# A fused RWKV and mixture-of-experts layer on one core: the first tiles' z, statistics, turns and copies are placed anew

## The chip, the cores and the metric

One core of a Trainium2 chip runs the whole kernel. The metric is device time in microseconds (us) of one execution, the median of several; lower is better. The engines are TensorE (PE; its weight loads are PEld), VectorE (DVE), ScalarE (ACT), GpSimd (POOL) and SyncE (SP, which here only issues DMAs). Each has its own queue and works it off in order; they wait for one another by semaphores.

## The reference

Input x is 16 sequences of 512 tokens with 128 features, all float32. Cut to what matters:

```python
x = L0_attn_x
x = x + rwkv_block(_layernorm(x, axis=-1), ...)
x = x + moe(_layernorm(x, axis=-1), ...)

def rwkv_block(x, ...):
    tm = time_mix(layernorm(x, ln1), ...)
    x = x + tm
    return x + channel_mix(layernorm(x, ln2), ...)

def time_mix(xn, ...):
    r = sigmoid(xn @ Wr.T); w = -exp(xn @ Ww.T); k = xn @ Wk.T; v = xn @ Wv.T
    ewk, decay = exp(w + k), exp(time_decay)
    # along the sequence: num = decay*num + ewk*v; den = decay*den + ewk
    return (r * num / (den + 1e-8)) @ Wo.T

def channel_mix(xn, ...):
    return sigmoid(xn @ Wrec.T) * (square(relu(xn @ Wkey.T)) @ Wval.T)

def moe(hidden, ...):     # 16 experts, top 1, and a shared expert of width 512
    return shared(hidden) + expert_of_largest_logit(hidden)
```

## The kernel before

A tile is one sequence: 512 tokens as four groups of 128. There are 16 tiles (t). The work on one tile runs through many rounds, and in a round each engine does one step of tile n, another of tile n − 1, and so on; `one_round(n)` of each engine spells this order out by hand, and `for t in at(b)` means the step of tile n − b. After the rounds come a sorted phase (tokens ordered by expert, one expert product for each slot of 128 tokens) and late parts of the shared expert, which aren't touched here.

The path of a tile, with the names that the profile shows:

- SP loads x into one of four buffers (line 370). The buffer of tile t takes tile t + 4, once GpSimd has made `xa`, the sum of x and a (line 1560).
- VectorE takes the statistics of x (`stA`, `mvA`), GpSimd turns them into factors (`smA`, with a power for the root), ScalarE writes `xn1tok`, TensorE turns it (`T1`, four 128x128 transposes, line 421), ScalarE copies it to `xn1T`.
- Four products (Ww, Wk, Wr, Wv; lines 595, 714, 602, 609) give the banks of w, k, r and v. ScalarE makes `ew`, then VectorE `z` = k − ew (line 1335, written into `ew`), ScalarE `e` = exp(z), VectorE `den` by a scan (line 1370), `ev` = e·v (line 1378), `q` = den·(1 + exp(−r)) (line 1383), four reciprocals of q (lines 1390, 1399, 1404, 1406), and between them `num` by a scan (line 1402).
- GpSimd multiplies num by the reciprocals, group by group, into q (lines 1604 to 1610); TensorE multiplies each group by Wo (lines 723 to 734).
- VectorE adds the result to the normed x, giving `a` (line 1343), takes its statistics (`stC`, `mvC`); GpSimd makes `smC` from the variance, first a small operation and then a power (lines 1529, 1531); VectorE writes `an` (line 1162); TensorE turns it (`T2`, line 421, into bank 7); ScalarE copies it to `xn2T` (line 908).
- Four key products (lines 521, 526, 531, 547), the gate product (line 535), squares on ScalarE (`k2`), the value products (line 427).
- VectorE joins values, gate and `xa` into the row of h and takes its statistics; GpSimd and ScalarE normalise it to `h`, and TensorE turns that (line 421, "ident,h"). Router and shared expert follow.

In the first rounds TensorE also multiplies the identity by itself (`warm`, line 458); the results are not used. There are 16 of these at the start, 4 behind each of the first two turns, 8 before the turn of tile 1 and 5 before the products of tile 2.

A bank of PSUM holds 128 rows of 512 float32. Bank 1 (`SMALL`) is used for router logits and ranks, from the round in which tile 0 has its h.

The functions that the change touches, as they were:

## Time and profile before

| | |
|---|---|
| time, median of 3 runs | 489.78 us (489.19 to 490.18) |
| profiled execution, its time | 489.62 us |
| profiled execution, its span (first to last instruction) | 487.6 us |
| TensorE busy | 474.3 us, 97% of the span |
| VectorE busy | 371.0 us, 76% |
| ScalarE busy | 323.7 us, 66% |
| GpSimd busy | 352.2 us, 72% |
| granted TensorE clock, mean | 0.998 of full |

The span is shorter than the time by what lies around it. A row of the timeline gives the start and the duration in us, the engine, the line of the kernel, the operation, what it writes and from what, its shape and how many there are; in brackets, how long the engine had been idle before it and what ended that. A float32 product shows as two records, so x10 means five products. Busy shares of TensorE rest on modelled ends.

### The profile page before, as it was taken

To read this page: it belongs to the slowest core of one execution; us is meant where nothing else is said; L and a number is where in the kernel's file an instruction comes from. 1 tells how busy PE (TensorE), PEld (TensorE's weight loads), DVE (VectorE), ACT (ScalarE), POOL (GpSimd) and SP (SyncE) were. 2 spreads that over 40 slices of the span, in tenths; PEclk is the share of its full clock that TensorE was granted. 3 is DMA by queue.
4 is the path that set the end of the run, shared out by engine and by line. 5 is a ranking of instruction groups with operands and counts; after the bars stand their busy time and mean duration, and the time that the engine had idled before them with its cause. 6 is when DMAs were issued, how large, how long until landed. Compare 5 with 4: busy or idle time off the path is not lost.

```text
span 487.6 us, 10435 instructions
## 1 busy us (share of the span) xinstructions
PE 474.3 (97%) x3079; PEld 385.7 (79%) x3079; DVE 371.0 (76%) x1056; ACT 323.7 (66%) x623; POOL 352.2 (72%) x573
## 2 busy tenths in 40 slices
PE   8998999999999999999999999999999999999995
PEld 7655777868777778686777867888799999999994
DVE  7889899899999999997899989837444555545535
ACT  2766887978978879777687886554265565555521
POOL 6665688898888888986788877777326676667760
PEclk9999999999999999999999999999999999999999
DMA  7007001101101011010101001111378854542028
GB/s 237 2 2 280 24 13 54 55 13 65 34 34 65 23 46 51 16 65 23 46 23 44 34 11 45 39 43 40 105 200 231 236 159 133 148 132 78 30 62 285
DMA packets 33032, 39.33 MB, mean 81 GB/s; under 512 B 4914, under 2 KB 29114, under 8 KB 32721
## 3 DMA queue, kind: packets, MB, share of 16 engines
q1 hardware_dynamic: 26640, 24.98, 17.7%
q0 software_dynamic: 5760, 13.16, 7.7%
q8 instruction: 26, 0.43, 0.4%
q10 hardware_dynamic: 576, 0.52, 0.3%
q14 instruction: 30, 0.24, 0.2%
HBM read 21.69 MB, written 17.93 MB: 81 GB/s over the span
## 4 chain that ended last, share of the span: by engine, by line
PE 82%; DVE 5%; POOL 4%; issue 4%; ACT 2%; DMA 1%; SPq 0%; POOLq 0%; DVEq 0%; ACTq 0%
PE bank L434 20%; PE bank L427 10%; PE bank L451 6%; PE bank L442 4%; PE bank L421 4%; PE bank L842 4%; PE bank L843 4%; PE bank L835 4%; PE bank L535 3%; PE bank L547 2%; PE bank L531 2%; PE bank L526 2%; PE bank L521 2%; PE bank L595 2%; PE bank L714 2%
## 5 line engine op out<-in xcount | busy, mean ns | idle before, releaser
L434 PE MATMUL bank<-hT,wm 128*128 128x256 f32 x512 | 124.7, 383 | 0.6 <-ACT kr L949 0.6
L434 PEld LDWEIGHTS bank<-hT,wm 128*128 128x128 f32 x512 | 92.2, 191 | 18.5 <-issue 8.3
L1569 POOL DMA_INDIRECT sorted_rows<-rows,posi x64 | 72.1, 1126 | 19.6 <-issue 16.9
L1653 POOL DMA_INDIRECT out<-shared x55 | 53.2, 967 | 37.2 <-DVE shared L1483 21.5
L427 PEld LDWEIGHTS bank<-wm,k 128*128 128x128 f32 x512 | 61.6, 192 | 7.3 <-issue 5.9
L427 PE MATMUL bank<-wm,k 128*128 128x128 f32 x512 | 62.2, 276 | 0.0
L1125 ACT ACTIVATE er<-bank 128x256 f32<-128x256 f32 x40 | 15.3, 383 | 44.3 <-PE bank L843 43.6
L1491 DVE TENSOR_TENSOR e<-er,bank 128x256 f32<-128x256 f32 x40 | 16.8, 421 | 23.0 <-ACT er L1125 20.2
L451 PE MATMUL bank<-wm,actA 128*128 128x128 f32 x240 | 33.0, 280 | 0.0
L985 ACT ACTIVATE h<-rows,smE 128x128 f32<-128x128 f32 x64 | 26.3, 482 | 7.1 <-POOL smE L1545 7.1
L1653 POOL DMA_INDIRECT out<-rows x24 | 23.1, 964 | 10.8 <-DVE rows L1483 5.1
L451 PEld LDWEIGHTS bank<-wm,actA 128*128 128x128 f32 x240 | 29.1, 192 | 0.2 <-issue 0.2
L1615 POOL TENSOR_SCALAR shared<-shared,smA 128x128 f32<-128x128 f32 x64 | 27.6, 442 | 0.0
L1593 POOL TENSOR_TENSOR smA<-smA,half 128x8 f32<-128x8 f32 x15 | 26.3, 1752 | 1.3
L914 ACT ACTIVATE xn1tok<-shared,smA 128x128 f32<-128x128 f32 x61 | 25.0, 481 | 2.8 <-POOL smA L1585 2.8
L1555 POOL TENSOR_SCALAR rows<-h,sc 128x128 f32<-128x128 f32 x64 | 25.4, 412 | 1.6
L1483 DVE TENSOR_TENSOR shared<-bank,shared 128x256 f32<-128x256 f32 x28 | 11.8, 423 | 17.0 <-PE bank L835 17.0
L908 ACT ACTIVATE xn2T<-bank,vec 128x512 f32<-128x512 f32 x16 | 12.5, 778 | 16.0 <-PE bank L421 16.0
L535 PEld LDWEIGHTS bank<-wm,xn2T 128*128 128x128 f32 x128 | 16.8, 192 | 7.6 <-issue 7.6
L1560 POOL TENSOR_TENSOR xa<-shared,a 128x512 f32<-128x512 f32 x16 | 20.4, 1275 | 0.0
L1162 DVE TENSOR_SCALAR an<-a,mvC,smC 128x128 f32<-128x128 f32 x64 | 18.6, 386 | 1.8 <-POOL smC L1531 1.8
L1370 DVE TENSOR_TENSOR_SCAN den<-decay,e 128x512 f32<-128x512 f32 x16 | 19.4, 1211 | 0.7 <-ACT e L1049 0.7
(256 smaller groups left out, 1286.8 us busy)
## 6 DMA issues: line engine op xcount, KB each, us to landing
shared<-sorted_rows SPq DMA_DIRECT2D x56, 128.5 KB, 3.0
shared<-x SPq DMA_DIRECT2D x16, 256.0 KB, 2.8
rows<-sorted_rows SPq DMA_DIRECT2D x24, 128.5 KB, 2.9
wexp<-w_exp SPq DMA_DIRECT2D x2, 1536.0 KB, 8.6
sorted_rows<-filler SPq DMA_DIRECT2D x17, 128.5 KB
shared<-out SPq DMA_DIRECT2D x6, 256.0 KB, 5.5
out<-shared SPq DMA_DIRECT2D x12, 128.0 KB, 2.7
sorted_rows<-rows,posi POOLq DMA_INDIRECT x64
```

Source lines behind the costliest of these rows:

```text
L427: ins = mm(grp(acc, g), grp(lhs, g), W(name, f), start=(f == 0 and g == 0), stop=(f == F // P - 1), skip_group_check=True)
L434: ins = mm(dst[:, j * HALF:(j + 1) * HALF], W(name, 2 * pair_ + j), src[:, half * HALF:(half + 1) * HALF], start=True, stop=True)
L451: ins = mm(grp(acc, 2 * half + g), lhs[:, at_:at_ + P], W("down", 2 * pair_ + j), start=(pair_ == 0 and j == 0 and g == 0), stop=(pair_ == ...
L535: ins = mm(grp(REC_B, g), grp(xn2T[t % 2], g), W("Wrec"), start=True, stop=True)
L914: ins = af(grp(xn1tok[t % 2], g), grp(xin[t % XR], g), ACT.Identity, bias=smA[t % 3][:, 5, g:g + 1], scale=smA[t % 3][:, 4, g:g + 1])
L985: ins = af(grp(h[t % 2], g), base_of(t)[:, g, :], ACT.Identity, bias=smE[t % 3][:, 3, g:g + 1], scale=smE[t % 3][:, 1, g:g + 1])
L1555: ins = g_.tensor_scalar(rows[t % 3][:, g, 0:D], grp(h[t % 2], g), sc[t % 2][:, g:g + 1], 1.0, ALU.mult, ALU.mult)
L1560: g_.tensor_tensor(xa[t % 3][:, :], xin[t % XR][:, :], a[t % 2][:, :], ALU.add).then_inc(s["xa"], 1)
L1569: g_.indirect_dma_start(sorted_ap, bass.IndirectOffsetOnAxis(posi[t % 3][:, g:g + 1].bitcast(U32), 0), rows[t % 3][:, g, :], None).then_in ...
L1593: g_.tensor_tensor(sm[:, 3:5, :], sm[:, 1:3, :], half8[:, :, :], ALU.pow).then_inc(s["pA"], 1)
L1615: ins = g_.tensor_scalar(grp(xn0[t % 4], g), grp(xin[t % XR], g), smA[t % 3][:, 0, g:g + 1], smA[t % 3][:, 3, g:g + 1], ALU.add, ALU.mult)
L1653: g_.indirect_dma_start(out, bass.IndirectOffsetOnAxis(xr[k % RING][:, j, D:D + 1].bitcast(U32), 0), xr[k % RING][:, j, D + 1:ROW], None, ...
```

## The change

It does the following, all for the first tiles except where said.

- `stats_of_x` of tiles 2 and 3 is done before the rounds start; tile 4's is done in the round that it was in, now ahead of `an` of tile 1. SP loads x of tile 3 ahead of the key weights.
- The constants `decay`, `rev` and `place` are made at other places of VectorE's queue.
- z of tile 1 moves behind the statistics of a of tile 0, and with it ScalarE's e of tile 1 behind its w of tile 2.
- For tiles 0 and 1, VectorE adds the epsilon to the variance of a itself (`smC`), and makes the product of num and the last reciprocal (group 2) itself.
- For tiles 0 and 1, `T2` is turned in two halves into two banks (7 and 1), copied in halves, and the first key product is made in halves.
- For all tiles, the products of GpSimd and of Wo go in the order of groups 1, 3, 0, 2 instead of 1, 0, 3, 2 and 0, 1, 3, 2.
- The sum `xa` of tiles 0 and 1 is made ahead of the products of the next tile.
- The five filler products before the products of tile 2 go, and the turn of x of tile 2 stands behind Wo of tile 0, ahead of the r and v products of tile 1.

```diff
-        EARLY_STATS = 3
-        WARM_FIRST, WARM_BEFORE, WARM_BEHIND = 16, (8, 5), 4
+        EARLY_STATS, IN_HALVES = 4, 2
+        WARM_FIRST, WARM_BEFORE, WARM_BEHIND = 16, 8, 4
+        def T2_of(t, half):
+            return SMALL if t < IN_HALVES and half else T2_B
...
             load_x(2)
+            load_x(3)
             sp.dma_start(wm[:, cut:cut2], w_main[:, cut:cut2]).then_inc(s["w_in1"], 16)
-            load_x(3)
...
+                if t < IN_HALVES:
+                    mm(KE_BANK[0][:, 0:HALF], W("Wkey", 0), xn2T[t % 2][:, 0:HALF], start=True, stop=True)
+                    wait(pe, "xn2T", t)
+                    mm(KE_BANK[0][:, HALF:T], W("Wkey", 0), xn2T[t % 2][:, HALF:T], start=True, stop=True).then_inc(s["K0"], 1)
...
                 for t in at(1):
+                    if t == 1:
+                        turn_x(t + 1)
                     if t not in (2, 3):
                         r_product(t)
...
                     if t == 0:
-                        turn_x(t + 2)
-                        warm(WARM_BEFORE[1])
                         w_product(t + 2)
                         r_product(t + 2)
-                    wait(pe, "an", t)
                     wait(pe, "a", t)
-                    transposes(T2_B, an[t % 2], "T2")
+                    for half in range(2):
+                        wait(pe, "an", t, half + 1)
+                        for g in range(2 * half, 2 * half + 2):
+                            ins = nc.tensor.transpose(grp(T2_of(t, half), g), grp(an[t % 2], g), ident[:, :])
+                        ins.then_inc(s["T2"], 1)
...
+                if t < IN_HALVES:
+                    for half in range(2):
+                        wait(act_e, "T2", t, half + 1)
+                        af(xn2T[t % 2][:, half * HALF:(half + 1) * HALF], T2_of(t, half)[:, half * HALF:(half + 1) * HALF], ACT.Identity,
+                           bias=V("b2"), scale=V("g2")).then_inc(s["xn2T"], 1)
...
                 for t in at(2):
-                    wait(dve, "Kp", t)
-                    wait(dve, "ew", t)
-                    v.tensor_tensor(ew[t % 2][:, :], K_B[:, :], ew[t % 2][:, :], ALU.subtract).then_inc(s["z"], 1)
+                    if t != 1:
+                        k_less_w(t)
+                    if t == 0:
+                        rev_const()
+                    if t == 3:
+                        place_const()
...
+                    if t < IN_HALVES:
+                        wait(dve, "agC", t, 2)
+                        v.tensor_scalar(smC[t % 3][:, 0, :], mvC[t % 3][:, :, 1], 1.0, LN_EPS, ALU.mult, ALU.add).then_inc(s["agC"], 1)
...
+                for t in at(2):
+                    if t == 1:
+                        k_less_w(t)
                 for t in at(3):
                     norm_a(t)
...
+                    if t < 2:
+                        wait(dve, "num", t)
+                        wait(dve, "rq2", t)
+                        v.tensor_tensor(grp(q[t % 2], 2), grp(num[t % 2], 2), grp(q[t % 2], 2), ALU.mult).then_inc(s["p2"], 1)
...
             half_tile()
+            decay_const()
+            stats_of_x(2)
             consts()
-            more_consts()
-            for t in range(2, EARLY_STATS):
-                stats_of_x(t)
+            stats_of_x(3)
...
+                for t in at(2):
+                    if t in (3, 4):
+                        sum_a(t - 3)
...
                 for t in at(5):
-                    sum_a(t)
+                    if t >= 2:
+                        sum_a(t)
```

How the queues stand in the program. On TensorE, from the last Wo product of tile 0 to the keys of tile 0 (an is turned at line 421 before, at line 778 now); before:

```order
L734 MATMUL bank7<-wm,q0 128x128
L602 MATMUL bank4<-xn1T1,wm 128x512
L609 MATMUL bank5<-xn1T1,wm 128x512
L421 MATMUL bank6<-ident,xn1tok0 128x128 x4
L458 MATMUL bank0<-ident 128x128 x5
L595 MATMUL bank2<-xn1T0,wm 128x512
L602 MATMUL bank4<-xn1T0,wm 128x512
L421 MATMUL bank7<-ident,an0 128x128 x4
L521 MATMUL bank2<-xn2T0,wm 128x512
```

and now:

```order
L743 MATMUL bank7<-wm,q0 128x128
L425 MATMUL bank6<-ident,xn1tok0 128x128 x4
L611 MATMUL bank4<-xn1T1,wm 128x512
L618 MATMUL bank5<-xn1T1,wm 128x512
L604 MATMUL bank2<-xn1T0,wm 128x512
L611 MATMUL bank4<-xn1T0,wm 128x512
L778 MATMUL bank7<-ident,an0 128x128 x2
L778 MATMUL bank1<-ident,an0 128x128 x2
L526 MATMUL bank2<-xn2T0,wm 128x256
L528 MATMUL bank2<-xn2T0,wm 128x256
```

The turn of x of tile 2 (xn1tok0) has moved up, the five fillers (ident) are gone, and the turn of an and the first key are in two parts.

On VectorE, from the last reciprocal of tile 1 to ev of tile 2 (ew0 is z of tile 2, stA0 the statistics of x of tile 4); before:

```order
L1406 RECIPROCAL q1<-q1 128x128
L1335 TENSOR_TENSOR ew0<-bank3,ew0 128x512
L1343 TENSOR_TENSOR a1<-bank7,shared 128x512
L1152 BN_STATS stC1<-a1 128x6 x4
L1157 BN_AGGR mvC1<-stC1 128x2 x4
L1162 TENSOR_SCALAR an1<-a1,mvC1,smC1 128x128 x4
L1370 SCALAR_TENSOR_TENSOR den0<-decay,e0 128x512
L1152 BN_STATS stA0<-shared 128x6 x4
L1157 BN_AGGR mvA1<-stA0 128x2 x4
L1378 TENSOR_TENSOR ev0<-e0,bank5 128x512
```

and now:

```order
L1450 RECIPROCAL q1<-q1 128x128
L1454 TENSOR_TENSOR q1<-num1,q1 128x128
L1271 TENSOR_TENSOR ew0<-bank3,ew0 128x512
L1381 TENSOR_TENSOR a1<-bank7,shared 128x512
L1177 BN_STATS stC1<-a1 128x6 x4
L1182 BN_AGGR mvC1<-stC1 128x2 x4
L1394 TENSOR_SCALAR smC1<-mvC1 128x4
L1177 BN_STATS stA0<-shared 128x6 x4
L1182 BN_AGGR mvA1<-stA0 128x2 x4
L1187 TENSOR_SCALAR an1<-a1,mvC1,smC1 128x128 x4
L1414 SCALAR_TENSOR_TENSOR den0<-decay,e0 128x512
L1422 TENSOR_TENSOR ev0<-e0,bank5 128x512
```

A product and a small operation are new, and the statistics of x of tile 4 have passed an1 and the scan.

On GpSimd, from the factors of x of tile 3 (smA0) to the products of tile 1; before, with xa0 following behind them:

```order
L1595 TENSOR_TENSOR smA0<-smA0 128x4
L1535 COPY rows0<-id_all 128x4
L1604 TENSOR_TENSOR q1<-num1,q1 128x128
L1606 TENSOR_TENSOR q1<-num1,q1 128x128
L1608 TENSOR_TENSOR q1<-num1,q1 128x128
L1610 TENSOR_TENSOR q1<-num1,q1 128x128
L1615 TENSOR_SCALAR shared<-shared,smA2 128x128 x4
```

and now:

```order
L1643 TENSOR_TENSOR smA0<-smA0 128x4
L1608 TENSOR_TENSOR xa0<-shared,a0 128x512
L1583 COPY rows0<-id_all 128x4
L1655 TENSOR_TENSOR q1<-num1,q1 128x128
L1656 TENSOR_TENSOR q1<-num1,q1 128x128
L1658 TENSOR_TENSOR q1<-num1,q1 128x128
L1666 TENSOR_SCALAR shared<-shared,smA2 128x128 x4
```

The sum xa0 stands ahead of the products, and one of the four products is gone from this queue.

## Rows read from the trace of the kernel before

**Rows 1.** The page's first part: each engine's busy us, share of the span, instructions.

```profile
...
PE 474.3 (97%) x3079; PEld 385.7 (79%) x3079; DVE 371.0 (76%) x1056; ACT 323.7 (66%) x623; POOL 352.2 (72%) x573
...
```

**Rows 2.** Busy us by stretches: the stretch, then each engine, TensorE's clock, DMA.

```profile
...
20.00:40.00 20.00, 18.48 (x102) 12.66 (x101) 16.74 (x48) 13.65 (x26) 11.88 (x25) 1.00 0.15 51
40.00:60.00 20.00, 18.89 (x102) 13.04 (x103) 18.37 (x57) 15.61 (x30) 13.45 (x25) 1.00 0.34 136
60.00:300.00 240.00, 239.40 (x1481) 180.79 (x1480) 219.99 (x641) 193.72 (x345) 202.09 (x352) 1.00 0.12 38
...
```

**Rows 3.** TensorE's waits, 0 to 75 us: for what, us in total, times, longest.

```profile
...
PE bank L521 <- ACT xn2T L908: 1.4, 2, 0.9
...
PE bank L421 <- ACT h L985: 0.9, 1, 0.9
...
PE bank L421 <- DVE an L1162: 0.3, 1, 0.3
```

**Rows 4.** The timeline of all engines, tile 0 from the last reciprocal to the first key.

```profile
...
19.06 0.90 DVE L1406 RECIPROCAL q<-q 128x128 f32<-128x128 f32 x1
...
20.05 0.46 POOL L1610 TENSOR_TENSOR q<-num,q 128x128 f32<-128x128 f32 x1
...
21.09 0.69 DVE L1343 TENSOR_TENSOR a<-bank,shared 128x512 f32<-128x512 f32 x1 [0.59 <-PE bank L734]
...
22.72 0.38 DVE L1157 BATCH_NORM_AGGREGATE mvC<-stC 128x2 f32<-128x6 f32 x4
...
23.05 1.28 PE L458 MATMUL bank<-ident 128*128 128x128 f32 x10
...
23.47 1.01 POOL L1531 TENSOR_TENSOR smC<-smC,half 128x4 f32<-128x4 f32 x1
...
24.16 1.04 PE L595 MATMUL bank<-xn1T,wm 128*128 128x512 f32 x2
...
24.51 1.11 DVE L1162 TENSOR_SCALAR an<-a,mvC,smC 128x128 f32<-128x128 f32 x4 [0.23 <-POOL smC L1531]
...
25.90 0.60 PE L421 MATMUL bank<-ident,an 128*128 128x128 f32 x4
...
26.59 0.77 ACT L908 ACTIVATE xn2T<-bank,vec 128x512 f32<-128x512 f32 x1
...
27.42 1.13 PE L521 MATMUL bank<-xn2T,wm 128*128 128x512 f32 x2 [0.92 <-ACT xn2T L908]
...
```

**Rows 5.** The timeline, tile 1 from the last reciprocal, to the turn of h.

```profile
...
31.57 0.89 DVE L1406 RECIPROCAL q<-q 128x128 f32<-128x128 f32 x1
...
33.38 0.39 PE L734 MATMUL bank<-wm,q 128*128 128x128 f32 x2
...
33.80 0.69 DVE L1343 TENSOR_TENSOR a<-bank,shared 128x512 f32<-128x512 f32 x1 [0.20 <-PE bank L734]
...
36.01 0.38 SPq L370 DMA_DIRECT2D shared<-x  x1
...
37.40 1.11 DVE L1162 TENSOR_SCALAR an<-a,mvC,smC 128x128 f32<-128x128 f32 x4 [1.59 <-POOL smC L1531]
...
39.57 0.84 DVE L1152 BATCH_NORM_STATS2 stA<-shared 128x6 f32<-128x128 f32 x4
...
40.74 0.65 DVE L1378 TENSOR_TENSOR ev<-e,bank 128x512 f32<-128x512 f32 x1
...
49.10 0.66 PE L421 MATMUL bank<-ident,h 128*128 128x128 f32 x4 [0.87 <-ACT h L985]
...
```

**Rows 6.** The page's groups of instructions: count, then busy us, mean ns, idle before.

```profile
...
L1125 ACT ACTIVATE er<-bank 128x256 f32<-128x256 f32 x40 | 15.3, 383 | 44.3 <-PE bank L843 43.6
L1491 DVE TENSOR_TENSOR e<-er,bank 128x256 f32<-128x256 f32 x40 | 16.8, 421 | 23.0 <-ACT er L1125 20.2
...
L1560 POOL TENSOR_TENSOR xa<-shared,a 128x512 f32<-128x512 f32 x16 | 20.4, 1275 | 0.0
...
```

**Rows 7.** Line 1383, all executions: duration in ns, least, median and most.

```profile
...
L1383 DVE SCALAR_TENSOR_TENSOR q<-den,er x16: 677/683/685, 14.7 to 296.6; 128x512 f32<-128x512 f32 x16
...
```

More of the change, by code:

```diff
@@ L514, in keys @@
             def keys(t):
-                wait(pe, "xn2T", t)
+                wait(pe, "xn2T", t, 1 if t < IN_HALVES else 2)
                 if t == 0:
@@ L520, in keys @@
                 wait(pe, "ew", t + 1 if t else 2)
-                mm(KE_BANK[0][:, :], W("Wkey", 0), xn2T[t % 2][:, :], start=True, stop=True).then_inc(s["K0"], 1)
+                if t < IN_HALVES:
+                    mm(KE_BANK[0][:, 0:HALF], W("Wkey", 0), xn2T[t % 2][:, 0:HALF], start=True, stop=True)
+                    wait(pe, "xn2T", t)
+                    mm(KE_BANK[0][:, HALF:T], W("Wkey", 0), xn2T[t % 2][:, HALF:T], start=True, stop=True).then_inc(s["K0"], 1)
+                else:
+                    mm(KE_BANK[0][:, :], W("Wkey", 0), xn2T[t % 2][:, :], start=True, stop=True).then_inc(s["K0"], 1)
                 wait(pe, "xn2T", t)
@@ L720, in one_round @@
                 for t in at(2):
-                    wait(pe, "p0", t)
+                    wait(pe, "p1", t)
                     wait(pe, "xn2T", t - 1)
-                    mm(grp(TM_B, 0), grp(q[t % 2], 0), W("Wo"), start=True, stop=True)
-                    wait(pe, "p1", t)
                     mm(grp(TM_B, 1), grp(q[t % 2], 1), W("Wo"), start=True, stop=True)
@@ L727, in one_round @@
                     mm(grp(TM_B, 3), grp(q[t % 2], 3), W("Wo"), start=True, stop=True)
+                    wait(pe, "p0", t)
+                    mm(grp(TM_B, 0), grp(q[t % 2], 0), W("Wo"), start=True, stop=True)
                 for t in at(5, B_TILES):
@@ L906, in copy_a @@
             def copy_a(t):
-                wait(act_e, "T2", t)
-                af(xn2T[t % 2][:, :], T2_B[:, :], ACT.Identity, bias=V("b2"), scale=V("g2")).then_inc(s["xn2T"], 1)
+                if t < IN_HALVES:
[3 more added lines that the diff above has]
+                           bias=V("b2"), scale=V("g2")).then_inc(s["xn2T"], 1)
+                else:
+                    wait(act_e, "T2", t)
+                    af(xn2T[t % 2][:, :], T2_B[:, :], ACT.Identity, bias=V("b2"), scale=V("g2")).then_inc(s["xn2T"], 2)
             def norm_x(t):
@@ L925, in exp_r, with exp_z @@
                 af(er[t % 2][:, :], R_B[:, :], ACT.Exp, scale=-1.0).then_inc(s["er1"], 1)
+            def exp_z(t):
+                wait(act_e, "z", t)
+                af(e[t % 2][:, :], ew[t % 2][:, :], ACT.Exp).then_inc(s["e"], 1)
             def one_more(t):
@@ L1047, in one_round @@
                 for t in at(2):
-                    wait(act_e, "z", t)
-                    af(e[t % 2][:, :], ew[t % 2][:, :], ACT.Exp).then_inc(s["e"], 1)
+                    if t != 1:
+                        exp_z(t)
                 for t in at(4):
@@ L1052, in one_round @@
                 for t in at(2):
+                    if t == 1:
+                        copy_x(t + 1)
                     if t != 2:
@@ L1153, in bn_stats_of, with bn_aggr_of @@
                 ins.then_inc(s[done], 1)
-            def bn_aggr_of(mv, st, done):
+            def bn_aggr_of(mv, st, done, count=1):
                 for g in range(G):
                     ins = v.bn_aggr(mv[:, g, :], st[:, g, :])
-                ins.then_inc(s[done], 1)
+                ins.then_inc(s[done], count)
             def normed(dst, src, mv, rs, done):
@@ L1162, in normed @@
                     ins = v.tensor_scalar(grp(dst, g), src(g), mv[:, g, 0:1], rs[:, g:g + 1], ALU.subtract, ALU.mult)
-                ins.then_inc(s[done], 1)
+                    if g % 2:
+                        ins.then_inc(s[done], 1)
             def consts():
@@ L1236, in stats_of_x, with k_less_w @@
                 bn_aggr_of(mvA[t % 3], stA[t % 2], "agA")
+            def k_less_w(t):
+                wait(dve, "Kp", t)
+                wait(dve, "ew", t)
+                v.tensor_tensor(ew[t % 2][:, :], K_B[:, :], ew[t % 2][:, :], ALU.subtract).then_inc(s["z"], 1)
             def first_variance():
```

34 lines of the change are left out of this document (21 added, 13 removed).

## The prediction, made before the changed kernel ran

> **What bounds the kernel now.** I read the busy times first. TensorE is busy for 474.3 of 487.6 us [rows 1], and the table by stretches says where the rest lies: it is busy for 18.48 of 20 us from 20 on, for 18.89 of the next 20, and then for 239.40 of 240, up to 300 [rows 2]. So from about 60 us on nothing but TensorE sets the pace, and its order of work there is left alone. Whatever it reaches 60 us earlier by, it should also end earlier by; a change that touches the first four tiles is worth that much and no more. The table of TensorE's waits names what it stands for in the first 75 us: 1.4 us for xn2T before the first keys of tiles 0 and 1 (0.9 the longer), 0.9 us for h before the first turn of h, 0.3 us for an [rows 3]. Small waits are not the whole story, since five filler products stand in front of one of them and hide a part. I therefore followed the first two tiles through the timeline [rows 4, 5]: a, its statistics, an, the turn T2, the copy, the first key. There VectorE is the engine that everybody waits for.
>
> The profiled execution took 489.62 us for a span of 487.6, so 2.0 us lie around the span. The median is 489.78, 0.16 more. A gain is taken off both.
>
> **The change, part by part.**
>
> *The last product of the gated output, tiles 0 and 1.* VectorE's last reciprocal of tile 0 ends at 19.06 + 0.90 = 19.96, GpSimd's product of that group at 20.05 + 0.46 = 20.51, and a begins at 21.09, 0.58 later [rows 4]. Now VectorE makes this product itself. No row has a product of 128 columns on VectorE; one of 256 takes 0.42 [rows 6], so it costs 0.21 to 0.42, and I take 0.29, nearer to the half. It ends at 20.29, and a begins at 20.87: 0.22 earlier (0.09 to 0.3).
>
> The product reads two operands from SBUF, as VectorE's q from den and er does: that took 677 to 685 ns in all sixteen executions [rows 7], with GpSimd busy for 72% of the span [rows 1]. Whatever GpSimd did beside it, VectorE lost nothing. The Trainium skill (SBUF — State Buffer, section "SBUF: two separate sides") says that the two share a port pair as an exclusive lock that whoever starts first keeps for a whole instruction. By that rule VectorE's new product could wait for a GpSimd instruction that reads SBUF, one like its product of 0.46 us [rows 4], at each of two tiles, and the gain below would be up to 0.9 us smaller: 488.8. The sixteen executions don't show it, and the sum is made without it.
>
> *From a to an, tile 0.* This took 24.51 − 21.09 = 3.42 us. Between the end of the mean and variance (22.72 + 0.38 = 23.10) and GpSimd's power at 23.47 lie 0.37 us for one small GpSimd operation and its handovers [rows 4]. That operation is now VectorE's. It can gain between nothing and 0.37; I take 0.08, since a handover stays. The statistics of x for tile 3, which stood in VectorE's queue here, go to the start, and z of tile 1 takes their place while GpSimd raises to the power. It is a pass over 512 columns like that of a, 0.69 us [rows 4], in the 1.41 us from 23.10 to 24.51: hidden. an begins at 24.51 − 0.22 − 0.08 = 24.2.
>
> *Halves.* All of an took 1.11 us and ended at 25.62; the turn began at 25.90, the copy at 26.59 and took 0.77, the first key began at 27.42 [rows 4]. TensorE reached the turn that late because of the five fillers at 23.05, after which the next product stood at 24.16: they cost 1.11 us and are gone. It now reaches the turn at about 24.8 and finds the first half of an at 24.2 + 0.56 + a handover = 24.8, the second at 25.35. A half copy lies between 0.38 (256 columns without scale and bias, [rows 6]) and 0.77; I take 0.57. Half a turn needs about half of the 0.69 us from turn to copy. So the copies end at 24.8 + 0.37 + 0.57 = 25.75 and, from the second bank, at about 26.3, and the second half of the first key begins at 26.4. It then has half the columns to go: key 0 is done 1.4 us earlier than now.
>
> *What takes most of that back.* The next thing that TensorE wants is the gated output of tile 1, and that is VectorE's chain: two scans, two passes and four reciprocals without a gap, from the end of an (25.62) to 31.57 + 0.89 = 32.46 [rows 4, 5]. It starts 0.3 earlier and gets the product (0.29 and a handover) at its end, so 32.5; z of tile 2 follows, some 0.65, and then a of tile 1 at 33.15 to 33.2 instead of 33.80. Gain here: 0.6. TensorE's last Wo product starts at 32.55 instead of 33.38 [rows 5], and TensorE stands for some 0.8 us before it.
>
> *From there to the first turn of h.* From a to an was 37.40 − 33.80 = 3.6 us, with GpSimd on the sum of x and a when it was wanted. It becomes about 3.35, as on tile 0, plus 0.15 because the statistics of x of tile 4 (the 0.84 us of row 39.57 and their means, 1.2 in all) now stand in a gap of 1.1. an of tile 1 begins at 36.7: gain 0.7. Behind an came a scan (39.57 − 38.51, about 1.1 us), then those statistics, then ev at 40.74, 2.23 us after an's end [rows 5]. They could not come sooner: x of tile 4 is loaded into the buffer of tile 0, and SP issued that load at 36.01, when GpSimd had made the sum of x and a. That sum, 1.28 us [rows 6], now stands ahead of GpSimd's products of tile 1, behind the power of tile 0 (done at 24.2) and five small operations for x of tile 3: done at 27 to 29. The load had landed within 39.57 − 36.01 = 3.6 us, so it lands by 32.6, and is read at about 35.4. ev then comes 1.1 us behind an, at 36.7 + 1.11 + 1.1 = 38.9 instead of 40.74: gain 1.8. From ev to the turn of h it is 49.10 − 40.74 = 8.36 us through VectorE, GpSimd and ScalarE [rows 5], which the change leaves alone (the values of tile 0, which join it on the way, are done by TensorE before): the turn begins at 47.3 instead of 49.10.
>
> Does TensorE get there in time? From its last Wo product of tile 1 to that turn it took 49.10 − 33.38 = 15.72 us, of which 0.3 + 0.5 + 0.9 were waits [rows 3], so 14.0 of work. 32.55 + 14.0 = 46.6; I allow 0.4 for a copy on ScalarE that comes late. It still arrives before h. So h decides, and the gain is **1.8 us**.
>
> *Edits that I cost at nothing.* The load of x of tile 3 passes that of the key weights: these come later by one load of x, and are first wanted at 26. The statistics of that x now stand ahead of z of tile 0 on VectorE, 1.2 us as for tile 4; the constants for ranks and places, and the statistics' own place, leave the same queue. If that doesn't balance, the first scan is late by the difference, a few tenths. The constants go into VectorE's waits for e of tile 0 and for Wo of tile 2; they are a few small instructions, and four such take 0.38 [rows 4], so about 0.4 each if the waits were gone. The new order of Wo products (groups 1, 3, 0, 2) holds for all tiles; from 60 us on TensorE has next to no wait. The sum of x and a is hidden in GpSimd's wait for num of tile 1; if that were gone, the products would be late by up to its 1.28.
>
> **The rivals.**
>
> *VectorE keeps most of it.* If the second tile gains its 0.6 to 0.75 us but the statistics of x of tile 4 don't leave the path (the product or the small operation is dearer than I think, the gap doesn't hold them), h comes only 0.75 earlier: 488.9. For it: VectorE is full in this stretch. Against: a gap of 1.1 holds all but 0.1 of the statistics' 1.2.
>
> *More than that.* TensorE loses 2.6 us in its named waits [rows 3] and 1.1 to fillers, 3.7 in all. Less the 0.8 that it waits anew, 2.9 could be won if h's way grew shorter too: 486.7.
>
> *Slower: x of tile 4 lands late.* The statistics of x of tile 4 now stand ahead of an of tile 1 on VectorE, and the load for them hangs on one GpSimd sum. If that sum were not made early, the load would land as now, at 39.5 at the latest; behind 1.2 us of statistics an would begin near 40.8, and ev at 43.0 instead of 40.74: up to 2.3 us slower, 491.9. It decides from a landing at 40.74 − 1.1 − 1.11 − 1.2 = 37.3 on; I expect 32.6 at the latest.
>
> *Slower: TensorE's clock falls.* The granted clock is 1.00 in each of these stretches [rows 2], the 2.4 GHz level, through waits of up to 0.9 us [rows 3]. The new waits are no longer than those. If it fell to 1.2 GHz from 20 to 30 us, the work of 10 us would take 20: with the gain lost too, up to 499. The Trainium skill (TensorE: Matmul & The Clock Gate, "What's actually happening") says that the low level is the default and that activity releases it, so taking fillers out speaks for this rival; no row of this trace shows a fall in the first 60 us.
>
> **How the numbers follow.** Forecast (gain of 1.0 to 2.7): 0.72; 489.62 − 1.8 = 487.8 by the profiled execution and 489.78 − 1.8 = 488.0 by the median, so **487.9**. More than 2.7: 0.03. VectorE keeps it (0 to 1.0): 0.17. x late: 0.04. Clock: 0.04. For the range: below, a gain of 2.7, 486.9; above, the first rival and 0.3 for the spread of the runs shown, 489.2. About 0.2% (1.0 us) is what a measurement of this kernel can tell from no change, so the limit is 488.8. Faster 0.75, same 0.17, slower 0.08.
>
> **What would show it.** Right: the turn of h near 47.3, the second half of the first key near 26.4, a of tile 1 near 33.2, ev of tile 2 near 38.9, and TensorE waiting for VectorE's product at Wo of tile 1. Wrong: x of tile 4 as the releaser of VectorE, a turn of h that waits past 48.3, waits of TensorE beyond 60 us that are not there now, or a granted clock under 1.00 between 20 and 60 us.

## The result: 0.24% slower, and the profile after

The changed kernel took 490.68 us (median of 22 runs, 489.36 to 492.19) beside 489.75 us of the kernel before on the same chip: a ratio of 1.0024, with a 95% interval of 1.0016 to 1.0031. I had forecast 487.9, faster. Its profiled execution took 490.40 us for a span of 488.7 (before: 489.62 for 487.6).

The page's first part for the changed kernel answers to [rows 1]. TensorE is 0.7 us less busy, VectorE 1.4 us busier.

```profile
...
PE 473.6 (97%) x3073; PEld 384.1 (79%) x3073; DVE 372.4 (76%) x1060; ACT 324.0 (66%) x625; POOL 351.4 (72%) x569
...
```

TensorE's waits from 0 to 75 us (for what, us in total, times, longest) answer to [rows 3]. The wait for the copy xn2T fell from 1.4 to 0.2, as intended. The wait for h grew from 0.9 to 1.6:

```profile
...
PE bank L425 <- ACT h L1007: 1.6, 1, 1.6
...
PE bank L732 <- POOL q L1655: 0.5, 1, 0.5
PE bank L743 <- DVE q L1454: 0.4, 2, 0.2
PE bank L778 <- DVE an L1187: 0.3, 1, 0.3
...
PE bank L526 <- ACT xn2T L922: 0.2, 1, 0.2
```

The timeline (start, us, engine, line, operation) answers to [rows 4, 5]. Look at the two pairs of xa on POOL and q on DVE:

```profile
...
19.77 0.29 DVE L1454 TENSOR_TENSOR q<-num,q 128x128 f32<-128x128 f32 x1
...
20.64 0.69 DVE L1381 TENSOR_TENSOR a<-bank,shared 128x512 f32<-128x512 f32 x1 [0.58 <-PE bank L743]
...
24.05 1.12 DVE L1187 TENSOR_SCALAR an<-a,mvC,smC 128x128 f32<-128x128 f32 x4 [0.59 <-POOL smC L1675]
...
26.40 0.62 PE L528 MATMUL bank<-xn2T,wm 128*128 128x256 f32 x2
26.66 1.27 POOL L1608 TENSOR_TENSOR xa<-shared,a 128x512 f32<-128x512 f32 x1
26.79 1.68 DVE L1427 SCALAR_TENSOR_TENSOR q<-den,er 128x512 f32<-128x512 f32 x1
...
```

```profile
...
33.98 0.69 DVE L1381 TENSOR_TENSOR a<-bank,shared 128x512 f32<-128x512 f32 x1
...
36.02 0.17 DVE L1394 TENSOR_SCALAR smC<-mvC 128x4 f32<-128x4 f32 x1
...
36.71 1.02 POOL L1675 TENSOR_TENSOR smC<-smC,half 128x4 f32<-128x4 f32 x1 [2.14 <-DVE smC L1394]
...
37.77 1.11 DVE L1187 TENSOR_SCALAR an<-a,mvC,smC 128x128 f32<-128x128 f32 x4 [0.38 <-POOL smC L1675]
...
39.93 0.66 DVE L1422 TENSOR_TENSOR ev<-e,bank 128x512 f32<-128x512 f32 x1
...
40.38 1.27 POOL L1608 TENSOR_TENSOR xa<-shared,a 128x512 f32<-128x512 f32 x1
40.51 1.69 DVE L1427 SCALAR_TENSOR_TENSOR q<-den,er 128x512 f32<-128x512 f32 x1
...
```

```profile
...
49.30 0.66 PE L425 MATMUL bank<-ident,h 128*128 128x128 f32 x4 [1.56 <-ACT h L1007]
...
```

The sum of x and a, which I had called hidden, now runs beside VectorE's q of the next tile. There q takes 1.68 and 1.69 us instead of 0.68 [rows 7], and ends 0.54 us after the sum: 26.79 + 1.68 = 28.47 against 26.66 + 1.27 = 27.93, and the second time 42.20 against 41.65. All that follows on VectorE comes 1.0 us later, then 1.0 more; ev of tile 2 gains 0.8 instead of 1.8, and the turn of h comes at 49.30 instead of 47.3.

The last microseconds also differ. From the end of VectorE's last sum to the end of the span (I call this the tail) it was 483.89 + 0.41 = 484.30 to 487.6, 3.3 us; now it is 484.13 to 488.7, 4.6. First the kernel before, the timeline:

```profile
...
483.34 1.89 ACTq L352 DMA_DIRECT2D out<-shared  x4
483.89 0.41 DVE L1467 TENSOR_TENSOR shared<-shared,bank 128x256 f32<-128x256 f32 x1
```

Then the changed kernel, the same view:

```profile
...
483.16 3.19 ACTq L356 DMA_DIRECT2D out<-shared  x4
483.71 0.42 DVE L1515 TENSOR_TENSOR shared<-shared,bank 128x256 f32<-128x256 f32 x1
```

ScalarE's queue needs 3.19 us instead of 1.89 to issue the last four stores. The list of DMA queues of the changed kernel from 479 to 490 us (queue and kind: packets, MB, share) has a row of queue 8 that the kernel before does not have in that stretch:

```profile
...
q8 instruction: 1, 0.02, 0.6%
...
```

That is a load of instructions, 16 KB in one packet, at 484.35 us, in the middle of the last stores. The kernel before has its last one on that queue at 473 us. The changed kernel also has one on queue 14 in this stretch (0.01 MB, at 489.8 us); kernels with a short tail have that one too, so it is left aside. I took the collision first and came to this tail only when removing the collision paid less than it should.

### The profile page after: what moved, and what is told of

The parts are those of the page before. It is cut to its first block, busy times and chain, and to the rows that moved or that the text cites. A ratio compares the mean times of both kernels' runs of the same rounds, so it can differ in the third digit from the quotient of the medians.

```text
span 488.7 us, 10444 instructions
## 1 busy us (share of the span) xinstructions
PE 473.6 (97%) x3073; PEld 384.1 (79%) x3073; DVE 372.4 (76%) x1060; ACT 324.0 (66%) x625; POOL 351.4 (72%) x569
## 4 chain that ended last, share of the span: by engine, by line
PE 75%; DVE 7%; issue 5%; POOL 5%; DMA 4%; ACT 2%; SPq 0%; DVEq 0%; POOLq 0%; ACTq 0%
PE bank L438 17%; PE bank L431 9%; PE bank L455 6%; PE bank L854 3%; PE bank L855 3%; PE bank L847 3%; PE bank L446 3%; PE bank L544 3%; PE bank L556 2%; PE bank L535 2%; PE bank L540 2%; PE bank L530 2%; PE bank L425 2%; PE bank L618 2%; PE bank L723 2%
## 5 line engine op out<-in xcount | busy, mean ns | idle before, releaser
L438 PEld LDWEIGHTS bank<-hT,wm 128*128 128x128 f32 x512 | 92.2, 190 | 18.4 <-issue 8.1
L1641 POOL TENSOR_TENSOR smA<-smA,half 128x8 f32<-128x8 f32 x15 | 24.9, 1659 | 1.2
L926 ACT ACTIVATE xn2T<-bank,vec 128x512 f32<-128x512 f32 x14 | 10.9, 778 | 15.5 <-PE bank L778 15.5
```

Of the source, the lines that this page charges most:

```text
L438: ins = mm(dst[:, j * HALF:(j + 1) * HALF], W(name, 2 * pair_ + j), src[:, half * HALF:(half + 1) * HALF], start=True, stop=True)
L1641: g_.tensor_tensor(sm[:, 3:5, :], sm[:, 1:3, :], half8[:, :, :], ALU.pow).then_inc(s["pA"], 1)
```

## Experiments

A time on the chip varies from run to run by more than most steps here, so for steps I count in each trace from the start of q of tile 0 to the turn of h: 49.10 − 14.74 = 34.36 us before, 49.30 − 14.46 = 34.84 after. In the first 14 us, where the change moved statistics and constants, the two families of kernels can't be told apart: q of tile 0 starts at 14.20 to 14.74 in three traces with the old order there and at 14.41 to 14.98 in eleven with the new one.

Ratios are to the kernel before on the same chip in the same job, with the 95% interval.

### What stretches q

**The sum behind q.**

```
+                        wait(gp, "q", t - 2)
                         sum_a(t - 3)
```

> The changed kernel with one thing moved: GpSimd makes the sums of x and a of tiles 0 and 1 only after VectorE's pass q of the next tile has ended, so beside the reciprocals. Theory (VectorE's q, with two operands in SBUF, waits for the whole of a GpSimd instruction that reads SBUF, and in the changed kernel it met the sum twice): both q come back to 0.68 us from 1.68 and 1.69; a of tile 1 begins near 33.0 instead of 33.98, ev of tile 2 near 38.0 instead of 39.93, the turn of h between 47.3 and 47.7 instead of 49.30; 1.5 to 2.0 us under the changed kernel, 0.5 to 1.1 us under the kernel before. Rival (something else that came with the change stretches q, such as the load of the expert weights that starts there, or a ScalarE pass beside it): both q stay at 1.5 to 1.7 us and the time stays at 490.7. Rival 2 (VectorE pays for the sum wherever it runs): the reciprocals beside it stretch by about 1 us and the time stays.

Measured: 488.48 us, ratio 0.9990 (0.9981 to 0.9999). The timeline:

```profile
...
27.04 0.68 DVE L1427 SCALAR_TENSOR_TENSOR q<-den,er 128x512 f32<-128x512 f32 x1
27.80 1.26 POOL L1608 TENSOR_TENSOR xa<-shared,a 128x512 f32<-128x512 f32 x1 [0.84 <-DVE q L1427]
...
39.42 0.68 DVE L1427 SCALAR_TENSOR_TENSOR q<-den,er 128x512 f32<-128x512 f32 x1
...
40.17 1.27 POOL L1608 TENSOR_TENSOR xa<-shared,a 128x512 f32<-128x512 f32 x1 [0.62 <-DVE q L1427]
...
40.73 1.26 DVE L1336 SCALAR_TENSOR_TENSOR rows<-rv,xa 128x512 f32<-128x512 f32 x1
...
```

Both q are back to 0.68, both rivals fall. In the changed kernel the load of the expert weights was issued at 28.37, when q had nearly ended, so it cannot have held q from 26.79 on; and the reciprocals beside the first sum take 0.95 and 0.89 here, 0.95 and 0.90 there. The turn of h comes at 47.77, 33.07 from q of tile 0: 1.77 less than in the changed kernel. It is still 0.5 later than forecast, and the last row shows why. The second sum now meets VectorE's next pass with two operands in SBUF (rv and xa of tile 0), which takes 1.26 instead of 0.69 and again ends 0.55 after the sum.

**The sum alone, on the kernel before.**

```
+                for t in at(2):
+                    if t in (3, 4):
+                        sum_a(t - 3)
...
-                    sum_a(t)
+                    if t >= 2:
+                        sum_a(t)
```

> The kernel before with one part of the change alone: the two sums of x and a at their new place. Theory: q of tiles 1 and 2 takes about 1.7 us instead of 0.68; GpSimd's power of tile 1 comes some 0.25 us earlier, since the sum no longer stands ahead of it; so the turn of h comes at 50.4 to 51.0 instead of 49.10 and the time is 1.2 to 2.0 us over the kernel before (491.0 to 491.8). If q does not meet the sum here (the other parts shift the two against each other), q keeps 0.68 and the time is that of before, or 0.25 less. Rival (the stretch belongs to another part of the change): q 0.68 although the sum runs beside it, time within 0.3 of before.

Measured: 490.20 us, ratio 1.0020 (1.0011 to 1.0029). The timeline has the first meeting without any other part of the change:

```profile
...
26.78 1.27 POOL L1560 TENSOR_TENSOR xa<-shared,a 128x512 f32<-128x512 f32 x1
26.92 1.67 DVE L1383 SCALAR_TENSOR_TENSOR q<-den,er 128x512 f32<-128x512 f32 x1
...
44.29 1.27 POOL L1560 TENSOR_TENSOR xa<-shared,a 128x512 f32<-128x512 f32 x1
...
```

The second did not come about: GpSimd reaches that sum behind the small statistics of tile 4, which are late in the old order, so it ran at 44.29, and q of tile 2 took 0.68. There is one stretch instead of the two that I expected, the turn of h comes 34.97 from q of tile 0, 0.6 later than before, and the time stays 0.8 us under the range that I had written down. This part by itself makes the kernel slower.

**The sum and the statistics back at their old places.** The sum as above, undone, and

```
-                    if t == EARLY_STATS:
-                        stats_of_x(t)
...
-                    if t > EARLY_STATS:
+                    if t >= EARLY_STATS:
```

> The changed kernel with the sums of x and a back at their old place, and the statistics of x of tile 4 with them (behind the first scan of tile 2, as before). Theory: q 0.68 twice; a of tile 1 near 33.0; GpSimd makes the sum ahead of the power of tile 1, so an of that tile begins near 37.0; the statistics stand between scan and ev again, ev of tile 2 near 40.1 instead of 40.74 in the kernel before; turn of h near 48.5; time 0.4 to 0.9 us under before, 1.3 to 1.9 under the changed kernel. Rival (the rest of the change gives nothing, the first tiles are bound by something else): turn of h at 49.1 or later and the time of before or above, 489.7 to 490.7.

Measured: 489.36 us, ratio 1.0005 (0.9996 to 1.0014), a miss: I expected 0.4 to 0.9 us under before. In the trace the steps are near what I wrote (q 0.68 twice, an of tile 1 at 37.29, ev of tile 2 at 40.63, the turn of h at 48.99, 34.01 from q of tile 0), so the rest gains 0.35 us there. The time does not show it. From VectorE's last sum to the end this kernel needs 489.1 − 484.3 = 4.8 us. This is where the tail became a suspect of its own. Counted from q of tile 0, ev of tile 2 comes at 25.65 here, at 24.14 with the sums behind q and at 26.00 before: of the 1.86 us that the whole change wins there once q is not held, 1.5 belong to the early sum and statistics.

**A pass with one operand in place of the sum.**

```
+                if t < 2:
+                    g_.tensor_scalar(xa[t % 3][:, :], a[t % 2][:, :], 1.0, 0.0, ALU.mult, ALU.add).then_inc(s["xa"], 1)
+                    return
```

> The changed kernel with the sums of x and a of tiles 0 and 1 replaced, at the same place, by a GpSimd pass that reads a alone (x is left out of the sum, for the time's sake; one operand in SBUF instead of two). Theory A (any GpSimd instruction that reads SBUF holds q off, as the Trainium skill, SBUF — State Buffer, section 'SBUF: two separate sides', has it): q ends 0.5 to 0.7 us after that pass, so it is still stretched, by as much as the pass lasts beyond q's start. Theory B (only two-operand instructions on both sides collide): both q take 0.68 us. Here one look: the durations in the trace decide, not the time.

The timeline:

```profile
...
26.63 0.63 POOL L1609 TENSOR_SCALAR xa<-a 128x512 f32<-128x512 f32 x1
26.75 1.04 DVE L1427 SCALAR_TENSOR_TENSOR q<-den,er 128x512 f32<-128x512 f32 x1
...
39.70 0.62 POOL L1609 TENSOR_SCALAR xa<-a 128x512 f32<-128x512 f32 x1
39.82 1.05 DVE L1427 SCALAR_TENSOR_TENSOR q<-den,er 128x512 f32<-128x512 f32 x1
...
```

q ends at 27.79, 0.53 after the pass (27.26), and the second time 0.55 after it. The pass is half as long, and q is held until the pass has ended, no longer. One operand on GpSimd's side is enough, so theory B falls. Theory A's "any GpSimd instruction" goes further than these traces (see below, on GpSimd's power).

**The sum in four pieces**, at the place that the change gave it (with three filler products, for the tail below):

```
-                g_.tensor_tensor(xa[t % 3][:, :], xin[t % XR][:, :], a[t % 2][:, :], ALU.add).then_inc(s["xa"], 1)
+                for g in range(G if t < 2 else 1):
+                    part = slice(g * P, (g + 1) * P) if t < 2 else slice(0, T)
+                    ins = g_.tensor_tensor(xa[t % 3][:, part], xin[t % XR][:, part], a[t % 2][:, part], ALU.add)
+                ins.then_inc(s["xa"], 1)
```

> The changed kernel with the three filler products (so without the late load), and the sums of x and a of tiles 0 and 1 left at the place that the change gave them, but made in four instructions of 128 columns instead of one of 512. Theory (VectorE waits for one whole GpSimd instruction, then takes its turn): q of tiles 1 and 2 is stretched by at most one piece, 0.46 us as GpSimd's product of that size, so it takes 0.7 to 1.2 us instead of 1.68; the sum ends later instead, by q's 0.5 to 0.7. The turn of h comes 0.9 to 1.8 us earlier than in the same kernel with whole sums, 487.4 to 488.6 us. Rival (GpSimd keeps the port until its queue is through): q about 1.7 us or more, and 489.2 us.

Measured: 486.87 us, ratio 0.9941 (0.9926 to 0.9956), the lowest ratio here, though its interval overlaps those of three others (0.9953, 0.9954 and 0.9964, in later sections). The timeline:

```profile
...
26.85 2.14 POOL L1610 TENSOR_TENSOR xa<-shared,a 128x128 f32<-128x128 f32 x4
26.98 0.87 DVE L1427 SCALAR_TENSOR_TENSOR q<-den,er 128x512 f32<-128x512 f32 x1
...
39.54 0.68 DVE L1427 SCALAR_TENSOR_TENSOR q<-den,er 128x512 f32<-128x512 f32 x1
39.63 2.64 POOL L1610 TENSOR_TENSOR xa<-shared,a 128x128 f32<-128x128 f32 x4
40.15 0.67 DVE L1332 SCALAR_TENSOR_TENSOR rv<-th,bank 128x512 f32<-128x512 f32 x1
...
40.85 0.69 DVE L1336 SCALAR_TENSOR_TENSOR rows<-rv,xa 128x512 f32<-128x512 f32 x1
...
```

q waits 0.19 at most. Neither rv, with one operand in PSUM, nor the pass of two SBUF operands behind it is held; that pass starts when a piece has 0.1 us to go. The wait goes to GpSimd: its four pieces take 2.14 and 2.64 us for some 1.8 (four of 0.45), the longest piece 0.95. VectorE waits for one instruction, not for the queue. The turn of h comes at 47.32, 32.68 from q of tile 0. With whole sums and the same three fillers (below) it is 34.87, so the pieces gain 2.2 us there, more than the 0.9 to 1.8 that I expected, and the time lies 0.5 us under my range. I had reckoned with a wait at both q; and the 0.37 us of the open point at the end are gone too.

### What lengthens the tail

The changed kernel's TensorE program is three products shorter: five fillers fewer, two half keys more. I counted TensorE's records in each trace (matmuls, weight loads and its sequencer's) and where the last 16 KB load falls among them. Each trace has 26 such loads on queue 8, in the mean 252 to 259 of TensorE's records apart; so I take them for loads of TensorE's instructions. In the kernel before, and in its variant with the sum alone (6684 records), it comes 125 records ahead of the last one, at 473 us. In the changed kernel and in its first three variants above (6672) it comes behind the last one. So I changed the number of fillers alone.

**Three fillers more, sums behind q**, and **three fewer, on the kernel before**:

```
-        WARM_FIRST, WARM_BEFORE, WARM_BEHIND = 16, 8, 4
+        WARM_FIRST, WARM_BEFORE, WARM_BEHIND = 16, 11, 4
```

```
-        WARM_FIRST, WARM_BEFORE, WARM_BEHIND = 16, (8, 5), 4
+        WARM_FIRST, WARM_BEFORE, WARM_BEHIND = 16, (5, 5), 4
```

> The kernel with the sums of x and a behind q (the first of these experiments), and three filler products more in front of the turn of x of tile 1, where TensorE waits 1.10 us. TensorE's program is then as long as in the kernel before (the changed kernel's is three products shorter). Theory T (the tail): in every kernel with the shorter program one load of TensorE's instructions, 16 KB, falls into the last stores, at 482 to 484 us, and the time from VectorE's last sum to the end is 4.6 to 5.2 us; in both with the longer one it comes some 11 us before TensorE ends, and that time is 3.3 us. So here the load comes back to about 469 to 470 us, the tail to 3.3 us, and the time falls by a further 1.0 to 1.5 us: 487.0 to 487.5 beside 489.2 of the kernel before. Rival (the tail follows the order of the stores, or chance): tail of 4.6 or more, time of that first experiment, 488.5, or 0.2 more.

> The kernel before with three of its eight filler products in front of the turn of x of tile 1 taken out, nothing else. Theory T: TensorE's program gets as short as the changed kernel's, the load of its instructions falls into the last stores, the tail grows from 3.3 to 4.6 us, and the kernel gets slower by 1.0 to 1.5 us (490.2 to 490.7 beside 489.2), although work is taken out and nothing else is moved. Rival (the fillers' only effect is the time they take, and TensorE waits for x there anyway): the time of before within 0.2.

Measured: 487.19 us, ratio 0.9954 (0.9941 to 0.9966) for the first, and 490.82 us, ratio 1.0039 (1.0026 to 1.0052) for the second, 0.1 us over its range. Dead products make one kernel 0.36% faster than it was without them (0.9990 above); fewer make the other 1.7 us slower. In the first the stores of the tail are issued quickly again:

```profile
...
481.51 1.89 ACTq L356 DMA_DIRECT2D out<-shared  x4
...
```

and in the second they are not, and the load is among them (timeline, and DMA queues from 479 to 490 us):

```profile
...
482.15 2.69 ACTq L352 DMA_DIRECT2D out<-shared  x4
...
```

```profile
...
q8 instruction: 1, 0.02, 0.6%
...
```

The profiled execution of the second was its fastest (489.21), with a tail of 4.1 us; the trace accounts for 0.8 of the 1.7 us, the rest is seen in the times only.

**The changed kernel, three fillers more.**

> The changed kernel with three filler products more in front of the turn of x of tile 1, the sums of x and a left where the change put them. Theory T: the load of instructions leaves the tail, time 1.0 to 1.5 us under the changed kernel, which itself is 0.24% over before: at 0.9990 to 1.0005 of the kernel before. What is then missing against the kernel with the sums behind q is what VectorE waits for GpSimd: 1.3 to 1.6 us. Rival: no change against the changed kernel, 1.0024 of before.

Measured: 489.27 us, ratio 1.0002 (0.9994 to 1.0011). Without the late load the change costs nothing and gains nothing: its gain and the two meetings cancel. (At the turn of h, 34.87 from q of tile 0, it is still 0.5 us behind the kernel before.)

**One filler more, two fillers more** (sums behind q; WARM_BEFORE 9 and 10):

> As the kernel with the sums behind q, with one filler product more in front of the turn of x of tile 1 (two fewer than in the kernel before, counted over the whole program). The question is how long TensorE's program has to be for the last load of its instructions to come before the end and not into the last stores. If the load hangs on a place that the two lengths lie on either side of, it comes either at 125 of TensorE's instructions before its last one, as in the kernels of the old length (then 487.0 to 487.5 us), or behind the last one, as in the shorter ones (then 488.3 to 488.7); nothing between. If the load comes the later the shorter the program is, it moves into the middle, some 4 us before the end.

> The same with two filler products more (one fewer than the old length). Same question: 125 instructions before TensorE's last one and 487.0 to 487.5 us, or behind it and 488.3 to 488.7 us; a place in between if the load moves with the length.

Measured: 488.65 us, ratio 0.9984 (0.9975 to 0.9993) with one, 487.30 us, ratio 0.9953 (0.9938 to 0.9968) with two. With one (6676 records) the load falls behind the last record, and the stores need 3.33 us; with two (6680) it falls 125 ahead of it, and they need 1.92. One product decides, and nothing lies between:

```profile
...
481.46 3.33 ACTq L356 DMA_DIRECT2D out<-shared  x4
482.01 0.41 DVE L1515 TENSOR_TENSOR shared<-shared,bank 128x256 f32<-128x256 f32 x1
```

```profile
...
481.08 1.92 ACTq L356 DMA_DIRECT2D out<-shared  x4
481.63 0.42 DVE L1515 TENSOR_TENSOR shared<-shared,bank 128x256 f32<-128x256 f32 x1
```

Over all fourteen traces the time from VectorE's last sum to the end is 3.2 to 3.7 us in the eight with 6680 records or more, and 4.1 to 5.2 in the six with fewer. That the load itself slows the stores is inferred from the two coming together in all fourteen; in one of the six (the pass with one operand) the stores are issued in 1.95 us, and the tail is 5.2 all the same.

### What the other parts are worth

Both start from the kernel with the sums behind q and three fillers more (0.9954). The product of group 2 back on GpSimd:

```
-                    if t < 2:
-                        wait(dve, "num", t)
-                        wait(dve, "rq2", t)
-                        v.tensor_tensor(grp(q[t % 2], 2), grp(num[t % 2], 2), grp(q[t % 2], 2), ALU.mult).then_inc(s["p2"], 1)
...
-                    if t >= 2:
+                    if True:
                         wait(gp, "rq2", t)
```

> As the first of these four (sums behind q, three fillers more), with the product of group 2 of the gated output back on GpSimd in tiles 0 and 1. The prediction had it at 0.22 us a tile on the way to a (0.09 to 0.3). If each tile's gain is carried to the turn of h: a of tile 0 0.2 later, a of tile 1 0.4 to 0.6 later, the turn of h 0.3 to 0.6 later, time 0.3 to 0.6 over the first of these four. Rival (VectorE is what the next tile waits for, and the 0.29 us that it no longer spends come back): a of tile 1 later by at most 0.2 and the time the same within 0.2.

Measured: 487.56 us, ratio 0.9970 (0.9958 to 0.9982). Counted from q of tile 0, a comes 0.12 later in tile 0 and 0.26 in tile 1, and the turn of h 0.28 later (33.35 against 33.07). That is just under the lower end of 0.3; the two times alone do not tell them apart.

The halves taken back (one bank, one copy, one first key; two fillers more keep the length):

```
-            return SMALL if t < IN_HALVES and half else T2_B
+            return T2_B
...
-                if t < IN_HALVES:
+                if False:
```

> The best kernel so far (sums behind q, TensorE's program as long as before) with the halves taken back in tiles 0 and 1: one bank, one copy of 512 columns, one first key of 512; two filler products more keep TensorE's program at its length. The prediction had the halves bring the first key of tile 0 1.4 us earlier and most of that taken back. Theory: TensorE waits for the copy again, 0.4 to 0.9 us at each first key, but VectorE and GpSimd set the turn of h; TensorE has 0.78 us of waiting at that turn and 0.4 at the output products to give, so the turn of h comes 0 to 0.4 us later and the time is 0 to 0.5 us over that kernel (487.2 to 487.7). Rival (TensorE's order is what decides): turn of h 0.8 us later or more, 488.0 and above.

Measured: 487.83 us, ratio 0.9964 (0.9950 to 0.9977). TensorE waits 1.4 us for the copies again, and 0.31 instead of 0.78 for h; the turn of h comes 33.08 from q of tile 0 against 33.07. TensorE had the time to give. At the turn of h the halves are worth nothing. The time is 0.1 us over my range, but the times do not tell the two kernels apart.

## Why the prediction was wrong

Its steps, counted from q of tile 0 (the predicted values less the 14.7 of [rows 7], exactly 14.74):

| | before | predicted | after | two fillers, sum behind q | three fillers, sum in pieces |
|---|---|---|---|---|---|
| a, tile 0 | 6.35 | 6.13 | 6.18 | 6.20 | 6.20 |
| an, tile 0 | 9.77 | 9.46 | 9.59 | 9.60 | 9.60 |
| a, tile 1 | 19.06 | 18.4 | 19.52 | 18.54 | 18.72 |
| an, tile 1 | 22.66 | 21.96 | 23.31 | 21.96 | 22.14 |
| ev, tile 2 | 26.00 | 24.16 | 25.47 | 24.14 | 24.33 |
| turn of h | 34.36 | 32.56 | 34.84 | 33.07 | 32.68 |

- **The failed step: the sum of x and a at no cost.** I listed it under the edits that cost nothing, "hidden in GpSimd's wait for num of tile 1". GpSimd was idle there; VectorE was not. Against the kernel with two fillers and the sum behind q, the changed kernel loses 0.98 us up to a of tile 1, and 1.0 at q of tile 2; 0.37 more at an of tile 1 stay open (below), and 0.57 come off, since the other kernel's second sum holds the pass behind rv.
- **Why I did not see it.** I read "Whatever GpSimd did beside it, VectorE lost nothing" out of sixteen equal durations [rows 7]. The busy share of GpSimd that I put beside it, 72% [rows 1], says nothing of these sixteen places. GpSimd did work at each of them, but on other things: twelve times on an indirect DMA (0.27 to 0.39 us of it left when q started), at tile 0 on its power over 8 columns (0.93 us left), at the other three on operations over 4 columns that were nearly over. It was never on a pass over 128 columns or more, so the row could not answer the question. Durations of a pass show what it costs beside a neighbour only if that neighbour was there; I should have looked at what ran on GpSimd at each start. The Trainium skill (SBUF — State Buffer, section "SBUF: two separate sides") states that a VectorE instruction with two inputs in SBUF and a GpSimd instruction that reads SBUF exclude each other for a whole instruction. The runs agree for GpSimd's passes over 128 and 512 columns: a wait to the end of a sum of 1.27 us, of a pass of 0.63, of one piece of the sum, and none for rv with one operand in PSUM. They do not bear it out for every GpSimd instruction that reads SBUF. In the changed kernel q of tile 0 starts 0.44 us into GpSimd's power over 8 columns, which has two operands in SBUF and 1.2 us to go, and takes 0.68 as ever (the timeline):

```profile
...
14.02 1.64 POOL L1641 TENSOR_TENSOR smA<-smA,half 128x8 f32<-128x8 f32 x1
14.46 0.68 DVE L1427 SCALAR_TENSOR_TENSOR q<-den,er 128x512 f32<-128x512 f32 x1
...
```

The same meeting leaves q at 0.68 or 0.69 in all the traces that have it. Why the power does not hold q where a pass of 0.63 us does, the runs do not show. I weighed the rule only for the new product. That product took 0.29 us, what I had taken; GpSimd waited instead: at each of the two tiles one of its four passes, started 0.04 us into the product, took 572 ns, where their median is 445.

- **The tail: a second failed step.** "Whatever it reaches 60 us earlier by, it should also end earlier by" holds for TensorE up to the turn of h of the last tile, near 334 us, but not for the kernel, which ends with the last store. I took five fillers out and counted only the time on TensorE. With the load of instructions in the last stores the changed kernel pays 0.22% (1.0024 against 1.0002), the one with the sums behind q 0.36%, the kernel before 0.39%: 1.1 to 1.9 us by the ratios, 0.8 to 1.7 by the medians.
- **What was right.** The product's price and a of tile 0; an of tile 0 within 0.15; the second half of the first key, at 11.94 from q of tile 0 against 11.66; the gain of 1.8 us at ev, most of it from the early statistics; the order of arrival, TensorE before h. With q not held, an of tile 1 and ev of tile 2 come within 0.03 us of the forecast. What is gained by the first turn of h is kept through the rounds, as I said: with two fillers and the sum behind q the first turn comes at 47.59 instead of 49.10, 1.51 us earlier, and the turn of tile 15 1.54 earlier (TensorE's timeline, the kernel before and then that one):

```profile
...
334.04 0.66 PE L421 MATMUL bank<-ident,h 128*128 128x128 f32 x4 [0.31 <-ACT h L985]
...
```

```profile
...
332.50 0.66 PE L425 MATMUL bank<-ident,h 128*128 128x128 f32 x4 [0.32 <-ACT h L1007]
...
```

- **Where luck comes in.** With q not held and the tail mended the time is 0.46 to 0.47% under before, some 2.3 us where 1.8 was forecast. But the steps account for less: 1.3 us at the turn of h, counted from q of tile 0. Of the rest up to 0.2 us lies ahead of q of tile 0; most arises behind the rounds, where TensorE waits for loads of the sorted rows and the traces shift against the kernel before by up to 0.7 us at one such place; the runs do not show that the change makes it. That this time reaches the forecast is therefore in part luck.
- **Sizes that were off.** The product on VectorE is worth 0.28 us at the turn of h, not 0.2 to 0.3 at each tile; the halves, which I had as most but not all taken back, nothing.
- **The rivals.** None was it. x of tile 4 landed in time: its statistics start at 36.10, right behind VectorE's small operation of 36.02. The granted clock stayed at 1.00 from 20 to 60 us. The time lies near that of "VectorE keeps most of it" plus a tail that no rival had, but by chance: that rival has the turn of h 0.75 us earlier, and it came 0.5 later, counted from q of tile 0. Of my signs of being wrong one came, a turn of h past 48.3.
- **Open.** In the changed kernel GpSimd's power of tile 1 starts 0.52 us after VectorE's small operation has ended (36.02 + 0.17 to 36.71), with GpSimd idle; on tile 0, and in the kernels with the sums behind q or in pieces, 0.15. It is the same 0.52 in the variant with one operand, in that with the sums at their old place, and with three fillers more. It costs 0.37 us of an, and I did not settle why. In just these four traces a load of instructions of 8 KB on queue 14 falls behind the start of that power, at 37.65 to 38.49 us; in the other seven with the small operation on VectorE it comes at 25.18 to 28.41. No run tests whether the one has to do with the other. Nor do the runs say by which rule the place of the last load jumps by 126 records when one product is added.

## What to carry to other kernels

An engine's idle time is free only if the work put there shares nothing with what runs beside it: before a pass over many columns is moved into GpSimd's gap, list VectorE's passes with two SBUF operands in that stretch, and where they meet make the GpSimd work in short instructions or hang it behind the pass. A duration that is constant in the trace proves insensitivity only to what stood beside it in that trace. When a change alters the length of an engine's program, look at the loads of instructions near the end of the run: this kernel, which ends in stores, lost 1 to 2 us to one of them, and a few dead products gave it back.

## What was not expected of the hardware

- VectorE's pass with two SBUF operands ends 0.53 to 0.55 us after the GpSimd pass that it met, whether that lasted 1.27 or 0.63 us; alone it takes 0.68. GpSimd's power over 8 columns, with 0.9 to 1.5 us left, and its indirect DMAs, with 0.3 to 0.4 left, do not hold it.
- The last load of TensorE's instructions stands either 125 records ahead of its last one or behind it, and 4 records of length (one product) decide. Behind it, the last four stores take 2.7 to 3.4 us to issue instead of 1.9, or land later.
- Two half copies on ScalarE, of 256 columns with scale and bias, take 1.02 us together where the whole one takes 0.77.
